# One stage from the first attention's sums to the router gates, and the two largest gates by two rounds of maximum

**Trace summary.** One profiled execution on the slowest core, in us unless ns is written; L12 is line 12 of the kernel. 1 busy time (PEld: TensorE's weight loads), 2 busy tenths in 40 slices (PEclk: granted clock), 3 DMA queues, 4 the chain that ended last, 5 costly groups with the idle time before them and its releaser, 6 DMA issues. The chain is left out here.

```text
span 3638.9 us, 75985 instructions
## 1 busy us (share of the span) xinstructions
PE 3204.0 (88%) x32286; PEld 2952.3 (81%) x32286; DVE 2072.1 (57%) x2285; ACT 782.2 (21%) x2004; POOL 230.6 (6%) x323
## 2 busy tenths in 40 slices
PE   3788877878559999787999999699999997999899
PEld 3468876878559999456999999679999996899766
DVE  6666548999542222553666766326767663566511
ACT  0534441020223444440110100120101102100232
POOL 0000000000012222001000100100001001000000
PEclk9879988999679999898999999899999998999989
DMA  3233355433156555401665655326656553755020
GB/s 115 45 53 51 48 73 138 113 98 107 42 189 233 185 180 174 87 18 52 174 160 150 171 139 153 82 69 167 169 143 174 145 142 95 182 139 139 13 61 28
DMA packets 178697, 427.02 MB, mean 117 GB/s; under 512 B 72623, under 2 KB 106675, under 8 KB 176993
## 3 DMA queue, kind: packets, MB, share of 16 engines
q1 hardware_dynamic: 161074, 385.77, 40.5%
q0 software_dynamic: 13904, 33.84, 3.0%
q10 hardware_dynamic: 3399, 2.76, 0.3%
HBM read 368.26 MB, written 54.02 MB: 116 GB/s over the span
## 5 line engine op out<-in xcount | busy, mean ns | idle before, releaser
L1825 PE MATMUL g1a_ps<-HX,g1a_x 125*125 125x129 f32 (+2 forms) x5200 | 573.7, 273 | 1.8 <-ACT HX L1750 1.8
L1825 PEld LDWEIGHTS g1a_ps<-HX,g1a_x 125*125 125x125 f32 x5200 | 573.6, 188 | 2.0 <-ACT g1a_grow L1782 2.0
L1825 PE MATMUL g2a_ps<-HX,g2a_x 125*125 125x129 f32 (+2 forms) x5200 | 572.1, 272 | 1.8 <-ACT HX L1750 1.8
L1825 PEld LDWEIGHTS g2a_ps<-HX,g2a_x 125*125 125x125 f32 x5200 | 571.9, 188 | 2.0 <-ACT g2a_grow L1782 2.0
L1696 DVE SCALAR_TENSOR_TENSOR g1a_x<-g1a_grow,g1a_least_row,g1a_ct 125x3125 f32<-125x3125 f32 (+2 forms) x104 | 347.6, 3349 | 177.3 <-PE g1a_ps L1825 160.3
L1696 DVE SCALAR_TENSOR_TENSOR g2a_x<-g2a_grow,g2a_least_row,g2a_ct 125x3125 f32<-125x3125 f32 (+2 forms) x104 | 347.7, 3349 | 175.9 <-PE g2a_ps L1825 159.5
L1825 PE MATMUL g0a_ps<-HX,g0a_x 125*61 125x65 f32 (+1 forms) x10000 | 316.0, 227 | 78.3 <-issue 51.3
L1825 PEld LDWEIGHTS g0a_ps<-HX,g0a_x 125*61 125x61 f32 (+1 forms) x10000 | 308.4, 141 | 85.9 <-issue 83.8
L1696 DVE SCALAR_TENSOR_TENSOR g0a_x<-g0a_grow,g0a_least_row,HX 125x3125 f32<-125x3125 f32 (+2 forms) x104 | 340.8, 3346 | 33.8 <-PE g0a_ps L1825 22.7
L1825 PE MATMUL g3a_ps<-HX,g3a_x 125*125 125x129 f32 (+2 forms) x2600 | 286.2, 272 | 1.7 <-ACT HX L1750 1.7
L1825 PEld LDWEIGHTS g3a_ps<-HX,g3a_x 125*125 125x125 f32 x2600 | 286.0, 188 | 1.8 <-ACT g3a_grow L1782 1.8
(11 more groups left out here) (574 smaller groups left out, 3531.3 us busy)
## 6 DMA issues: line engine op xcount, KB each, us to landing
HX<-counted SPq DMA_DIRECT2D x100, 683.6 KB
g1a_ct<-counted SPq DMA_DIRECT2D x100, 683.6 KB
g2a_ct<-counted SPq DMA_DIRECT2D x100, 683.6 KB
moe_wa<-in_L_ffn_W SPq DMA_DIRECT2D x56, 1024.0 KB
counted<-HX SPq DMA_DIRECT2D x12, 1367.2 KB
HX<-counted SPq DMA_DIRECT2D x100, 79.3 KB
g1a_ct<-counted SPq DMA_DIRECT2D x100, 79.3 KB
g2a_ct<-counted SPq DMA_DIRECT2D x100, 79.3 KB
```

The source lines that it names most:

```text
L1825: return nc.tensor.matmul(ps[64 * j:64 * j + b - a, c, col:col + f1 - f0], x[:, (step * J + j) % XR, t * R + a:t * R + b], HX[:, sb, gr * ...
```

**Starting point.**

| stretch of the span, us | what runs | PE busy, us | DVE busy, us | ACT busy, us | granted clock | DMA share |
|---|---|---|---|---|---|---|
| 928 to 936 | g0a: last products, moves, divisions | 7.51 | 6.40 | 7.66 | 1.00 | 0.02 |
| 936 to 943 | g0a: last moves, divisions | 0 | 5.68 | 1.02 | 0.81 | 0 |
| 943 to 952 | st3: 25 row statistics, from 943.57 on, 8.26 us | 0 | 8.35 | 1.28 | 0.50 | 0 |
| 952 to 956 | st3: mean, deviation | 0 | 2.05 | 0.63 | 0.50 | 0 |
| 956 to 975 | nm3: norms, turns, logits | 17.77 | 8.01 | 6.46 | 0.50 | 0.02 |
| 975 to 988 | nm3: turns, logits | 11.81 | 0.37 | 3.04 | 0.50 | 0 |
| 988 to 1007 | gt0: gates | 0 | 14.30 | 1.65 | 0.50 | 0.99 |
| 1007 to 1060 | route, start of moe | 18.03 | 32.66 | 10.08 | 0.60 | 0.45 |

**Computes.**

```python
# end of the attention, per head
alpha = jnp.exp(alpha - jax.lax.stop_gradient(m)[dst])
denom = jax.ops.segment_sum(alpha, dst, num_segments=N)
alpha = alpha / (denom[dst] + 1e-16)
out = jax.ops.segment_sum(h[src] * alpha[:, :, None], dst, num_segments=N)
x = x + relu(out.reshape(N, H * C) + bias) + mix
# the mixture of experts
xt = _layernorm(x, axis=-1)
logits = xt @ Wr + br                      # 8 experts
probs = jax.nn.softmax(logits, axis=-1)
top_p, top_idx = jax.lax.top_k(probs, 2)
weights = top_p / top_p.sum(axis=-1, keepdims=True)
xn = (xt - mu) * jax.lax.rsqrt(var + LN_EPS)   # a second norm, then the experts
```

**Patch.** The divisions of g0a's last group move out of that stage. Its raw sums are kept in a tile RAW that outlives it, and one stage, router, does the rest in 8 chunks of 3 tiles (the last of 4): divide and add to X, statistics by bn_stats and bn_aggr, root on ScalarE, reciprocal and shift; ScalarE norms the rows (before: VectorE) and copies the turned tiles. The 16 weight loads are issued at this stage's start. The pick of two experts takes the largest, breaks ties by position, subtracts it out and takes the largest again, both here and in ffn. The diff, cut to its core:

```diff
                     if g.out == "elu" and 0 <= c - 2 < CH:
                         elu(gr, c - 2)
-                    if 0 <= c < CH:
+                    if 0 <= c < CH and (g.out != "relu" or gr < GR - 1):
                         for j in range(J):
                             divide(gr, c, j)
...
+    def prepare(self):
+        self.nc.vector.tensor_scalar(self.order[:], self.m.iota[0:R, 0:self.E], -1.0, float(self.E), ALU.mult, ALU.add)
...
+        def take_largest(values, chosen):
+            nc.vector.tensor_reduce(red[:], values, AX_X, ALU.max)
+            drain()
+            nc.vector.tensor_tensor(same[:], values, self.spread(red[:]), ALU.is_equal)
+            drain()
+            nc.vector.tensor_tensor(same[:], same[:], self.order[:].unsqueeze(1).to_broadcast([R, T, E]), ALU.mult)
+            drain()
+            nc.vector.tensor_reduce(red[:], same[:], AX_X, ALU.max)
+            drain()
+            nc.vector.tensor_tensor(chosen, same[:], self.spread(red[:]), ALU.is_equal)
+            drain()
...
+        first, second = self.pick[:, 0], self.pick[:, 1]
+        take_largest(PR, first)
+        nc.vector.scalar_tensor_tensor(out=rest[:], in0=first, scalar=-2.0, in1=PR, op0=ALU.mult, op1=ALU.add)
         drain()
-        for e in range(E):
-            pe_ = PR[:, :, e:e + 1].to_broadcast(wide)
-            nc.vector.tensor_tensor(self.cmp[:], pe_, PR, ALU.is_gt)
+        take_largest(rest[:], second)
+        nc.vector.tensor_tensor(same[:], first, second, ALU.add)
+        drain()
+        if PICK is not None:
+            nc.vector.tensor_copy(PICK.rearrange("p e t -> p t e"), same[:])
+        if self.second_softmax:
+            nc.vector.tensor_reduce(red[:], PR, AX_X, ALU.max)
             drain()
-            nc.vector.tensor_tensor(self.rank[:], self.rank[:], self.cmp[:], ALU.add)
-            drain()
-            if e < E - 1:
-                after = [R, T, E - 1 - e]
-                nc.vector.tensor_tensor(self.cmp[:, :, e + 1:], PR[:, :, e:e + 1].to_broadcast(after), PR[:, :, e + 1:], ALU.is_equal)
-                drain()
-                nc.vector.tensor_tensor(self.rank[:, :, e + 1:], self.rank[:, :, e + 1:], self.cmp[:, :, e + 1:], ALU.add)
-                drain()
-        nc.vector.tensor_scalar(self.rank[:], self.rank[:], 2.0, None, ALU.is_lt)
-        if PICK is not None:
-            drain()
-            nc.vector.tensor_copy(PICK.rearrange("p e t -> p t e"), self.rank[:])
-        if self.second_softmax:
-            nc.vector.tensor_reduce(self.red[:], PR, AX_X, ALU.max)
-            drain()
-            nc.vector.tensor_tensor(PR, PR, self.spread(self.red[:]), ALU.subtract).then_inc(self.step, 1)
+            nc.vector.tensor_tensor(PR, PR, self.spread(red[:]), ALU.subtract).then_inc(self.step, 1)
             dve.wait_ge(self.ex, 2)
-        drain()
-        nc.vector.tensor_tensor(PR, PR, self.rank[:], ALU.mult)
+        nc.vector.tensor_tensor(PR, PR, same[:], ALU.mult)
         divide(PR)
         nc.vector.tensor_copy(GATE.rearrange("p e t -> p t e"), PR)
 
 
+def stage_router(nc, m, raw, left_cols, X, w, b, E, XN, PR, AGAIN, GATE, PICK, ahead, ahead_in):
+
+    F, CH, per, RINGS = 64, 8, 3, 4
+    tiles = [range(per * c, per * c + per if c < CH - 1 else T) for c in range(CH)]
+    with Stage(nc, "router") as s:
+        wt, bt, xT = s.sb("w", [P, 2, E]), s.sb("b", [R, E]), s.sb("xT", [P, 2, N])
+        rec, st, agg, eps = s.sb("rec", [R, 2, T]), s.sb("st", [R, T, 6]), s.sb("agg", [R, T, 2]), s.sb("eps", [R, 1])
+        dev, rstd, shift, spread2 = s.sb("dev", [R, T]), s.sb("rstd", [R, T]), s.sb("shift", [R, T]), s.sb("spread2", [R, T])
+        ps, psl = s.ps("ps", RINGS), s.ps("psl", 1)
+        gm = GateMath(nc, s, m, PR, E, False, GATE, PICK)
+        loaded, eps_set, row_var, row_dev, row_done = [s.sem(n) for n in ("loaded", "eps_set", "row_var", "row_dev", "row_done")]
+        normed, turned, copied, full, again_var, again_dev = [s.sem(n) for n in ("normed", "turned", "copied", "full", "again_var", "again_dev")]
         block = s.block()
+
+        def chunk_of(t):
+            return min(t // per, CH - 1)
 
         @block.sync
         def _(sp):
+            sp.dma_start(wt[:], w.rearrange("(c p) e -> p c e", p=P)).then_inc(loaded, 16)
+            sp.dma_start(bt[:], b.partition_broadcast(R)).then_inc(loaded, 16)
             for dst, src in ahead:
                 sp.dma_start(dst, src).then_inc(ahead_in, 16)
 
         @block.vector
         def _(dve):
+            def divide(c):
+                t0, t1 = tiles[c][0], tiles[c][-1] + 1
+                nc.vector.reciprocal(rec[:, :, t0:t1], raw[:, :, t0:t1, F])
+                nc.vector.drain()
+                for j in range(2):
+                    rows = raw[:, j, t0:t1, 0:F]
+                    nc.vector.tensor_tensor(rows, rows, rec[:, j, t0:t1].unsqueeze(2).to_broadcast([R, t1 - t0, F]), ALU.mult)
+                nc.vector.drain()
+                for j in range(2):
+                    xt = X[:, t0:t1, left_cols + j * F:left_cols + (j + 1) * F]
+                    nc.vector.scalar_tensor_tensor(out=xt, in0=raw[:, j, t0:t1, 0:F], scalar=0.0, in1=xt, op0=ALU.max, op1=ALU.add)
+                nc.vector.drain()
+
+            def sums(c):
+                if raw is not None:
+                    divide(c)
+                for t in tiles[c]:
+                    nc.vector.bn_stats(st[:, t, :], X[:, t, :])
+                nc.vector.drain()
+                for t in tiles[c]:
+                    last = nc.vector.bn_aggr(agg[:, t, :], st[:, t, :])
+                last.then_inc(row_var, 1)
+
+            def finish(c):
+                t0, t1 = tiles[c][0], tiles[c][-1] + 1
+                dve.wait_ge(row_dev, c + 1)
+                nc.vector.reciprocal(rstd[:, t0:t1], dev[:, t0:t1])
+                nc.vector.drain()
+                nc.vector.scalar_tensor_tensor(out=shift[:, t0:t1], in0=agg[:, t0:t1, 0], scalar=-1.0, in1=rstd[:, t0:t1],
+                                               op0=ALU.mult, op1=ALU.mult).then_inc(row_done, 1)
+            nc.vector.memset(eps[:], EPS).then_inc(eps_set, 1)
+            for c in range(CH):
+                sums(c)
+                finish(c)
+            gm.prepare()
+            nc.vector.drain()
+            nc.vector.tensor_tensor(spread2[:], agg[:, :, 1], rstd[:], ALU.mult)
+            nc.vector.drain()
+            nc.vector.tensor_tensor(spread2[:], spread2[:], rstd[:], ALU.mult).then_inc(again_var, 1)
+            dve.wait_ge(again_dev, 1)
+            nc.vector.reciprocal(AGAIN, dev[:])
+            dve.wait_ge(loaded, 32)
+            dve.wait_ge(full, 1)
+            nc.vector.tensor_tensor(PR, psl[0:R, 0, 0:T * E].rearrange("p (t e) -> p t e", t=T), bt[:].unsqueeze(1).to_broadcast([R, T, E]), ALU.add)
+            nc.vector.drain()
             gm.compute(dve)
+
+        @block.tensor
+        def _(pe):
+            def turn(t):
+                pe.wait_ge(normed, t + 1)
+                if t >= RINGS:
+                    pe.wait_ge(copied, t - RINGS + 1)
+                for c in range(2):
+                    last = nc.tensor.transpose(ps[:, t % RINGS, c * R:(c + 1) * R], XN[:, t, c * P:(c + 1) * P], m.ident[0:R, 0:R])
+                last.then_inc(turned, 1)
+
+            def logits(t):
+                pe.wait_ge(copied, t + 1)
+                for c in range(2):
+                    last = nc.tensor.matmul(psl[0:R, 0, t * E:(t + 1) * E], xT[:, c, t * R:(t + 1) * R], wt[:, c, :], start=(c == 0), stop=(c == 1))
+                return last
+            for t in range(3):
+                turn(t)
+            pe.wait_ge(loaded, 32)
+            for t in range(T):
+                if t + 3 < T:
+                    turn(t + 3)
+                last = logits(t)
+            last.then_inc(full, 1)
 
         @block.scalar
         def _(act):
+            def root(c):
+                t0, t1 = tiles[c][0], tiles[c][-1] + 1
+                act.wait_ge(row_var, c + 1)
+                nc.scalar.activation(dev[:, t0:t1], agg[:, t0:t1, 1], ACT.Sqrt, bias=eps[:, 0:1]).then_inc(row_dev, 1)
+
+            def copy(t):
+                act.wait_ge(turned, t + 1)
+                nc.scalar.activation(xT[:, :, t * R:(t + 1) * R], ps[:, t % RINGS, 0:2 * R].rearrange("p (c n) -> p c n", c=2), ACT.Copy).then_inc(copied, 1)
+            act.wait_ge(eps_set, 1)
+            for c in range(CH):
+                root(c)
+                act.wait_ge(row_done, c + 1)
+                for t in tiles[c]:
+                    nc.scalar.activation(XN[:, t, :], X[:, t, :], ACT.Identity, bias=shift[:, t:t + 1], scale=rstd[:, t:t + 1]).then_inc(normed, 1)
+                    if t > 1:
+                        copy(t - 2)
+            act.wait_ge(again_var, 1)
+            nc.scalar.activation(dev[:], spread2[:], ACT.Sqrt, bias=eps[:, 0:1]).then_inc(again_dev, 1)
+            copy(T - 2)
+            copy(T - 1)
             gm.exponential(act, 0)
 
 
...
```

(53 more changed lines are left out.)

**Predicted.** VectorE was taken to limit the new stage; with the shorter pick and hidden load issuing, route would start near 989.5 instead of 1010.2, 20 us less. A little was taken off, giving 3614 us, range 3607 to 3621.

**Outcome.** The edit hardly moved the run time (-0.46%).

The changed kernel takes 3616.25 us (median of 4 runs, 3612.78 to 3621.5), the kernel before beside it 3633.05 (4 runs, 3631.06 to 3634.46). The ratio is 0.9954, 95% interval 0.9938 to 0.9969: 11 to 23 us faster. The profiled execution took 3617.82 us, with a span of 3616.0 us and a granted clock of 0.939.

The account below looks back on a forecast made before the run.

Parts of the forecast that it names:

- The pick: In the gates: picking experts falls from 12.9 us in some 30 steps to 12 steps at 0.44 us, 5.3 us.
- The queue: Before route: the weight-load queue was busy 2.0 us past the gates; issued from 939 on, 21 us of issuing is hidden.
- VectorE as the limit of the merged stage: In the merged stage: VectorE limits at about 3.9 us per 3-tile chunk; 25 tiles take 32 us, to 970.
- The divisions moved out of the attention: End of the attention: ends with ScalarE's last move at 937.1, not the division at 942.7; new stage starts near 938.
- The feared loss: Merged stage: ScalarE reloads its table (1.28 us) twice a chunk, 20 us; 3641 us with dearer round trips; slower: 0.02.
- Later stages: After route starts: later stages should keep their lengths, with the pick in ffn about even.

**Why the prediction was right, and where a term of it was not.**

The forecast was 3614 us, range 3607 to 3621, and the kernel took 3616.25. The sum had the stage route, which follows the gates, start 20.7 us sooner (1010.2 to 989.5); the trace has 18.9, counted from the attention's last ScalarE move. The sum of the gains was nearly right; how it was shared out among the parts of the change was not.

**The main cause.** The 18.9 us come in two nearly equal parts: 8.9 us from the shorter pick together with the early issue of the weight loads, neither of which is worth more than 1.1 us alone, and 10.0 us from the merged stage, mostly as VectorE's statistics now run beside TensorE's products. With only the new pick and the early issue put into the kernel before, the stretch from the attention's last move to route fell from 73.1 to 64.2 us and the ratio was 0.9963; the merged stage took it on to 54.2. With the divisions left in the attention, the merged stage took 35.2 us from the first statistics to the bias add, and the separate stages, with the same pick and issue, 44.3 us: 9.1 us less, of which 0.9 is the start of the norm stage that fell away and the rest overlap, which also hides TensorE's 1.9 us wait for a small bias load. Between the bias add and route it is another 1.2 us, mostly the start of the gates' stage.

**The pick** was put at 12.9 us going to 5.3, from 12 steps of 0.44. It takes 5.3 us. The length was right, but the prediction listed it as a gain of its own beside 2.0 us for the queue (the queue that issues the weight loads was busy 2.0 us past the gates). They don't stand by themselves: with the new pick alone the kernel took 3636.4 us against 3637.1, as the queue held the barrier until 1009.2 anyway; with the loads issued early and the old pick the stretch lost 1.1 us; with both it lost 8.9. The sum came out right because the change has both.

The Trainium skill's page "VectorE: DVE Perf Modes", section "Rules for kernel authors", says to bring down the count of operations rather than of semaphores. The trace agrees: each of the new pick's 12 operations, be it maximum, comparison, product or sum, takes 0.36 or 0.37 us and starts 0.44 us after the one before it, and the pick got shorter about in step with its count, from 32 operations, some of them narrower, to 12.

**The queue** was put at 2.0 us. The wait behind the gates did vanish, but with the early issue alone, in the three separate stages, only 1.1 us of the 2.0 were left as a gain, because the router's small bias load, issued just before 8 MB of weights, kept TensorE waiting 1.98 us instead of 0.92.

**VectorE as the limit of the merged stage, 3.9 us a chunk of three tiles.** It measured 3.83, with aggregation at 0.32 (0.4 was estimated) and a wait of 0.36 for the root. The stage to the bias add took 40.9 us, not 39, and that accounts for the 1.8 us by which the gain fell short. The first chunk took 1.36 us more than the others (5.19 against 3.83): ScalarE's table load of 1.28 us ran only after the first statistics, and the sum had no term for it. The end of the stage, from VectorE's last shift (963.95) through the last norms, copies and logits to the bias add, took 8.1 us where the sum had 7. The other chunks gave back some 0.6 us.

**The divisions moved out of the attention** were listed as the first gain, as the attention then ends 5.6 us sooner. This step failed as an attribution. With them put back into the attention and all else as changed, the stretch was 53.8 us against 54.2, and the kernel took 3618.3 us, ratio 0.9945 against 0.9954, the intervals overlapping. With the divisions moved the stage starts 5.5 us sooner, but it is 5.7 us longer (40.9 us to the bias add against 35.2), as VectorE, its limit, carries 1.7 us of divisions a chunk. Without them VectorE waits for others, and TensorE, busy for all of the 15 us that were looked at, sets a pace of 3.46 us a chunk at its half clock. The sum was not hurt, since the 3.9 us a chunk already held the divisions; only the list of gains was.

**The feared loss**, about 20 us by a reload of ScalarE's table between root and norm in each chunk, did not come: one load at 934.43 serves all 9 roots (8 of the chunks and one more at the end), 25 norms and 25 copies. The Trainium skill's page "ScalarE: Activation LUTs", section "Table sets: the hidden batching unit", says that cheap functions such as copy and identity sit in every set; this trace agrees.

**Later stages** were to keep their lengths. From route's first matmul to the end it took 2628.7 us before and 2631.5 after. That 2.8 us was not traced to a cause. It isn't in the next stages: the experts' last products start 456.6 us after route in both traces. Nor is it the new pick in ffn, as with the new pick alone the part behind route's start took 2628.8 us. The four traces with the early issue have 2630.6 to 2633.3 us there, the two without it 2628.7 and 2628.8; whether the issue is the reason or chance between executions isn't shown, and the part ahead of the change moves by up to 11 us between executions with the same instructions.

**What to carry to other kernels.**

At a barrier, ask of each engine and of each issuing queue when it would be done; shortening the last but one is worth nothing until the last is moved too, and two changes that are nothing apart can be 9 us together. When work moves into an overlapped stage, charge it to the engine that will limit that stage: with the divisions on the limiting VectorE the stage started 5.5 us sooner and lasted 5.7 us longer. Look also where a table load will stand: here it ran behind the stage's first wait for statistics and cost its full 1.28 us.

**What the runs showed of the hardware that was not expected.**

- Issuing 16 loads (8 MB) kept the issuing queue busy for 21 to 22 us, 988.25 to 1009.16 before and 931.97 to 953.83 after, while the transfers ran at some 350 GB/s. That is 1.3 to 1.4 us a load against 0.4 us for each of the router's two small loads, and not far from the 24 us that 8.4 MB take at that rate (an estimate from these numbers). With the new pick alone this issuing held the barrier until 1009.19, 9.5 us after the gates, although nobody waited for the data yet.
- A small load issued just ahead of a large batch landed about 1 us later than without the batch (TensorE's wait for it 1.98 us against 0.92).
- The table load lasted 1.28 us and the root started 0.02 us after it.
- ScalarE's norm of a 125x256 tile takes 0.59 us, VectorE's 0.42 (25 of them 8.17 us, as each overlaps the next). By an estimate from that, three norms would add 1 us to VectorE's 3.83 us a chunk, so the slower engine looks like the better place; no run had them on VectorE in the merged stage.
